# Attention and mixing layer on eight cores: start of the loads, order of the second sequence's loads, order of the last stage's loads, place of the key norms

### Which function is being tuned?

```python
# x: (16, 2048, 2048) float32, one layer
def attn(h):                                   # h = layernorm(x)
    q = rmsnorm(h @ Wqa, q_w) @ Wqb            # 1536 latents -> 16 heads x (128 + 64)
    ckv = h @ Wkva                             # 512 latents + 64 shared key columns
    kv = rmsnorm(ckv[..., :512], kv_w) @ Wkvb  # 16 heads x (128 keys + 128 values)
    q_pe, k_pe = rope(q[..., 128:]), rope(ckv[..., 512:])
    p = softmax(causal([q_nope, q_pe] @ [k_nope, k_pe].T * 192 ** -0.5))
    return (p @ v) @ Wo
x = x + attn(layernorm(x))
h = layernorm(x)
x = x + einsum('btd,rde->bte', h, factors) / sqrt(8) + bias   # 8 factors of 2048 x 2048
```

### What does the change do?

Four x tiles are loaded at the start, the third and fourth into `rq` and `sinR`, which are not in use yet; the identity has a semaphore of its own; the rotation tables come in a first quarter and the rest. TensorE turns tiles 2 and 3 right behind the first unit. In the reload of the second sequence the latents `ckv` go behind the four groups of `qa`, `rq`, `cosR`, `sinR`. In the last stage the factors go ahead of later x tiles. The norm of the rotated keys (`kpnorm`) moves from before the fill and its step 8 to steps 3 and 14, with VectorE's parts.

```diff
 def tensor_program(e):
-    e.wait_ge(s_const, 80)
+    e.wait_ge(s_id, 16)
+def x_tile(k):
+    return {2: rq, 3: sinR}.get(k, xs[k % 2])
+def wait_x(e, k):
+    if k in (2, 3):
+        e.wait_ge(s_xf[k - 2], 16)
+    else:
+        e.wait_ge(s_x[k % 2], 16 if k < 2 else 16 * (k // 2))
 def tensor_krot(e, gi):
+    if gi == 0:
+        e.wait_ge(s_const, 64)
 def tensor_first_groups(e):
     tensor_unit(e, 0, 0)
+    for k in range(2, 4):
+        for g in range(4):
+            tensor_turn1(e, k, g)
     tensor_unit(e, 0, 1)
     tensor_kpe(e, 0)
-    for g in range(4):
-        tensor_turn1(e, 2, g)
     tensor_sumk(e, 0)
-    for g in range(4):
-        tensor_turn1(e, 3, g)
     tensor_unit(e, 1, 0)
 def tensor_heads(e):
-    tensor_kpnorm(e, 0)
...
-            if n == -1 and s == 8:
-                tensor_kpnorm(e, 1)
+            if n == -1 and s in (3, 14):
+                tensor_kpnorm(e, 0 if s == 3 else 1)
 def vector_program(e):
-    e.wait_ge(s_const, 80)
 def vector_kpe(e, gi):
     if gi == 0:
         e.wait_ge(s_tab, 32)
+    elif gi == 2:
+        e.wait_ge(s_tab2, 32)
 def vector_ckv(e, gi, u):
+    if gi == 0 and u == 0:
+        e.wait_ge(s_const, 64)
 def vector_heads(e):
-    e.memset(kpeT1[64:65, :], -1.0)
-            if n == -1 and s == 4:
+            if n == -1 and s == 8:
                 vector_kpmax(e, 0)
+            if n == -1 and s == 10:
                 e.wait_ge(s_kpl, 16)
                 vector_kpsq(e, 1)
-            if n == -1 and s == 12:
+            if n == -1 and s == 16:
                 vector_kpmax(e, 1)
+                e.memset(kpeT1[64:65, :], -1.0)
 def scalar_program(e):
-    e.wait_ge(s_const, 80)
 def sync_program(e):
-    sync_x1(e, 0)
-    sync_x1(e, 1)
-    e.dma_start(out=ident[:], in_=identc[:]).then_inc(s_const, 16)
+    e.dma_start(out=ident[:], in_=identc[:]).then_inc(s_id, 16)
+    for k in range(4):
+        sync_x1(e, k)
 def sync_proj(e):
-    for k in range(2 * NG - 2):
-        e.wait_ge(s_ln1, k + 1)
-        sync_x1(e, k + 2)
-        if k == 1:
-            e.dma_start(out=cosR[:], in_=cosc[:]).then_inc(s_tab, 16)
-            e.dma_start(out=sinR[:], in_=sinnc[:]).then_inc(s_tab, 16)
+    e.dma_start(out=cosR[:, 0:512], in_=cosc[:, 0:512]).then_inc(s_tab, 16)
+    e.wait_ge(s_ln1, 4)
+    e.dma_start(out=sinR[:, 0:512], in_=sinnc[:, 0:512]).then_inc(s_tab, 16)
+    e.wait_ge(s_wa[3], 16)
+    sync_x1(e, 4)
+    sync_x1(e, 5)
+    e.wait_ge(s_wa[6], 16)
+    e.dma_start(out=cosR[:, 512:S], in_=cosc[:, 512:S]).then_inc(s_tab2, 16)
+    e.dma_start(out=sinR[:, 512:S], in_=sinnc[:, 512:S]).then_inc(s_tab2, 16)
+    for k in range(6, 2 * NG):
+        e.wait_ge(s_ln1, k - 1)
+        sync_x1(e, k)
 def sync_second(e):
-    e.wait_ge(s_v, 4 * NH)
-    for g in range(4):
-        sl = slice(g * 512, (g + 1) * 512)
-        e.dma_start(out=ckv_v[:, :, sl], in_=ckv_s[:, :, sl]).then_inc(s_ckl[g], 16)
     for g in range(4):
         sl = slice(g * 512, (g + 1) * 512)
         e.wait_ge(s_q_ev, 4 * (NH - 1) + g + 1)
...
         e.dma_start(out=sinR[:, sl], in_=sr_s[:, sl]).then_inc(s_qal[g], 16)
+    e.wait_ge(s_v, 4 * NH)
+    for g in range(4):
+        sl = slice(g * 512, (g + 1) * 512)
+        e.dma_start(out=ckv_v[:, :, sl], in_=ckv_s[:, :, sl]).then_inc(s_ckl[g], 16)
 def sync_last(e):
-    for i in range(3):
-        sync_x(e, i)
-    sync_ot(e, 1)
+    sync_x(e, 0)
     e.dma_start(out=biasb[:], in_=fbias[:]...).then_inc(s_bb, 16)
     for g in range(1, 4):
         e.dma_start(out=f_g[g][:]..., in_=f_s[:, g * 512:(g + 1) * 512]...).then_inc(s_fl[g], 16)
+        if g == 1:
+            sync_x(e, 1)
+    sync_ot(e, 1)
+    sync_x(e, 2)
```

More of the change, by code:

```diff
@@ L188, in build_nc @@
     sem = lambda name: nc.alloc_semaphore(name=name)
-    s_const = sem("const"); s_cc = sem("cc"); s_tab = sem("tables")
+    s_id = sem("ident"); s_const = sem("const"); s_tab2 = sem("tables2")
+    s_xf = [sem("xfirst2"), sem("xfirst3")]; s_cc = sem("cc"); s_tab = sem("tables")
     s_x = [sem("xload0"), sem("xload1")]
@@ L776, in vector_stats @@
     def vector_stats(e, k):
-        e.wait_ge(s_x[k % 2], 16 * (k // 2 + 1))
+        wait_x(e, k)
         e.wait_ge(s_mv1, k)
@@ L781, in vector_stats @@
             e.bn_stats(out=bsta[:, g * 6:(g + 1) * 6],
-                       in_=xs[k % 2][:, g * 512:(g + 1) * 512]).then_inc(s_bs1, 1)
+                       in_=x_tile(k)[:, g * 512:(g + 1) * 512]).then_inc(s_bs1, 1)
         e.wait_ge(s_bs1, 4 * k + 4)
@@ L789, in vector_norm @@
             e.wait_ge(s_tL, 4 * (k - 1))
-        e.tensor_scalar(out=ln1_bf[k % 2][:], in0=xs[k % 2][:], scalar1=mva[:, 0:1],
+        e.tensor_scalar(out=ln1_bf[k % 2][:], in0=x_tile(k)[:], scalar1=mva[:, 0:1],
                         scalar2=rs1[:, 1:2], op0=ALU.subtract, op1=ALU.mult).then_inc(s_ln1, 1)
@@ L1142, in scalar_first_groups @@
         scalar_square(e, 0, 0)
+        for k in range(2, 4):
+            for g in range(4):
+                scalar_turn1(e, k, g)
         scalar_square(e, 0, 1)
-        for g in range(4):
-            scalar_turn1(e, 2, g)
         scalar_rk(e, 0)
-        for g in range(4):
-            scalar_turn1(e, 3, g)
         scalar_square(e, 1, 0)
@@ L1280, in sync_x1 @@
         sq, tt = tile_of(k)
-        e.dma_start(out=xs[k % 2][:], in_=x_in[sq, tt * 128:(tt + 1) * 128, :]).then_inc(s_x[k % 2], 16)
+        landed = s_xf[k - 2] if k in (2, 3) else s_x[k % 2]
+        e.dma_start(out=x_tile(k)[:], in_=x_in[sq, tt * 128:(tt + 1) * 128, :]).then_inc(landed, 16)
     def sync_proj(e):
-        for k in range(2 * NG - 2):
-            e.wait_ge(s_ln1, k + 1)
-            sync_x1(e, k + 2)
-            if k == 1:
-                e.dma_start(out=cosR[:], in_=cosc[:]).then_inc(s_tab, 16)
-                e.dma_start(out=sinR[:], in_=sinnc[:]).then_inc(s_tab, 16)
+        e.dma_start(out=cosR[:, 0:512], in_=cosc[:, 0:512]).then_inc(s_tab, 16)
[10 more added lines that the diff above has]
+            sync_x1(e, k)
     def sync_second(e):
-        e.wait_ge(s_v, 4 * NH)
-        for g in range(4):
-            sl = slice(g * 512, (g + 1) * 512)
-            e.dma_start(out=ckv_v[:, :, sl], in_=ckv_s[:, :, sl]).then_inc(s_ckl[g], 16)
         for g in range(4):
```

### What does the profiler show before the change?

One profiled execution on the slowest core, in us unless ns is written; L12 is line 12 of the kernel. 1 busy time (PEld: TensorE's weight loads), 2 busy tenths in 40 slices (PEclk: granted clock), 3 DMA queues, 4 the chain that ended last, 5 costly groups with the idle time before them and its releaser, 6 DMA issues.

```text
span 3183.9 us, 62549 instructions; the slowest of 8 cores (3171.3 to 3183.9 us)
## 1 busy us (share of the span) xinstructions
PE 3053.8 (96%) x22360; PEld 1847.0 (58%) x22360; DVE 1401.3 (44%) x2894; ACT 1193.8 (37%) x1793; POOL 361.6 (11%) x354
## 2 busy tenths in 40 slices
PE   5999999799999999989999999999899999999998
PEld 4999999455555555545555555555444444444444
DVE  3454544454545545534555455454233333333332
ACT  2333333155565555645565655656111100110010
POOL 0111100011111101100111101100111111111111
PEclk8999999999999999999999999999999999999999
DMA  9333543266666667696667666632822322223221
GB/s 206 108 130 114 122 97 64 37 115 122 128 135 127 128 122 129 132 232 136 120 124 138 124 128 123 132 71 65 268 93 93 106 93 80 93 93 106 93 80 53
DMA packets 106932, 370.88 MB, mean 116 GB/s; under 512 B 8528, under 2 KB 53584, under 8 KB 75792
## 3 DMA queue, kind: packets, MB, share of 16 engines
q0 software_dynamic: 39776, 212.36, 34.8%
q1 hardware_dynamic: 66864, 154.52, 14.5%
HBM read 340.63 MB, written 78.91 MB: 132 GB/s over the span
## 4 chain that ended last, share of the span: by engine, by line
PE 87%; DVE 4%; issue 3%; SPq 3%; DMA 3%; ACT 1%; DVEq 0%; ACTq 0%
PE psA L366 14%; PE psB L743 14%; PE psA L716 13%; PE psB L552 9%; PE psB L649 7%; PE psA L631 6%; PE psA L629 6%; PE psB L516 5%; PE psB L580 4%; PE psB L495 3%; SPq L1302 2%; DMA sinR<-sinnc 1%; PE psB L731 1%; PE psB L538 1%; PE psB L389 1%
## 5 line engine op out<-in xcount | busy, mean ns | idle before, releaser
L1223 ACT ACTIVATE ptpool<-psA 128x1024 bf16<-128x1024 f32 (+2 forms) x640 | 573.3, 896 | 554.2 <-PE psA L631 549.3
L743 PE MATMUL psB<-f_g,ln2T 128*128 128x512 bf16 x2048 | 452.9, 382 | 9.2 <-DMA f_g<-f_s 7.5
L716 PE MATMUL psA<-act,otp 128*128 128x512 bf16 x2048 | 453.7, 380 | 1.4 <-ACT otT L1212 1.1
L629 PE MATMUL psA<-QnT,KnT 128*128 128x512 bf16 (+3 forms) x1280 | 438.3, 347 | 0.0
L631 PE MATMUL psA<-QpeT,kpeT 65*128 65x512 bf16 (+3 forms) x1280 | 432.9, 348 | 0.0
L552 PE MATMUL psB<-act,wqbnh 128*128 128x512 bf16 x1536 | 395.0, 380 | 23.4 <-DVE QnT L919 14.1
L366 PE MATMUL psA<-ln1T,wa_bf 128*128 128x256 bf16 x3584 | 409.5, 273 | 0.0
L366 PEld LDWEIGHTS psA<-ln1T,wa_bf 128*128 128x128 bf16 x3584 | 348.5, 98 | 39.4
L649 PEld LDWEIGHTS psB<-Vh,ptpool 128*128 128x128 bf16 x4352 | 288.3, 97 | 135.5 <-issue 47.5
L649 PE MATMUL psB<-Vh,ptpool 128*128 128x129 bf16 x4352 | 352.5, 220 | 10.1 <-DVE ptpool L986 3.1
L743 PEld LDWEIGHTS psB<-f_g,ln2T 128*128 128x128 bf16 x2048 | 201.3, 98 | 255.4 <-issue 17.6
(11 more groups left out here) (111 smaller groups left out, 3092.4 us busy)
## 6 DMA issues: line engine op xcount, KB each, us to landing
acc_f<-fac POOLq DMA_DIRECT2D x128, 1024.0 KB, 8.6
xs<-x SPq DMA_DIRECT2D x32, 1024.0 KB, 5.9
xr<-x SPq DMA_DIRECT2D x32, 1024.0 KB, 5.5
out<-xr SPq DMA_DIRECT2D x32, 1024.0 KB, 4.1
ot_s<-otT SPq DMA_DIRECT2D x32, 512.0 KB, 4.4
otp<-ot_s SPq DMA_DIRECT2D x15, 1024.0 KB, 8.3
wqbnh<-wqbn POOLq DMA_DIRECT2D x32, 384.0 KB, 5.9
wo_s<-wo POOLq DMA_DIRECT2D x16, 512.0 KB, 6.1
```

Of the source, the lines that this page charges most:

```text
L629: e.matmul(out=psA[:, so + col:so + col + wd], lhsT=KnT[hb][:, kt * 128:(kt + 1) * 128], rhs=QnT[hb][:, q0:q0 + wd], start=(col != 256), s ...
L716: ins = e.matmul(out=psA[:, g * 512:(g + 1) * 512], lhsT=ot[:, hh, (i % 2) * 128:(i % 2) * 128 + 128], rhs=wo_v[:, g, hh, :], start=(hh == ...
L743: ins = e.matmul(out=psB[:, g * 512:(g + 1) * 512], lhsT=ln2T[i % 2][:, kb * 128:(kb + 1) * 128], rhs=f_g[g][:, kb * 512:(kb + 1) * 512], ...
L1223: e.activation(out=ptpool[:, po:po + w], in_=psA[:, so:so + w], func=AF.Exp).then_inc(s_pt, 1)
```

### How fast was the old version?

| | |
|---|---|
| median of 3 runs | 3183.02 us (3181.71 to 3353.11) |
| the profiled execution's own time | 3185.43 us |
| its span, slowest core | 3183.9 us (cores 3171.3 to 3183.9) |
| PE busy | 3053.8 us (96%) |
| DVE / ACT / POOL busy | 1401.3 / 1193.8 / 361.6 us (44 / 37 / 11%) |
| chain that ended last | PE 87%, DVE 4%, issue 3%, SPq 3%, DMA 3%, ACT 1% |
| DMA, mean over the span | 370.88 MB, 116 GB/s |

### What was predicted before the run?

TensorE was taken to bound the kernel, so only its waits could be gained and new ones cost in full. The terms -18 - 6 - 6 - 9 + 43 made about +4 us: 3187 us, range 3164 to 3206.

### What happened to the run time?

The kernel now needs 1.0% more time.

The changed kernel takes 3213.31 us (median of 3 runs, 3212.85 to 3218.3), 30 us more than before: ratio 1.0102, 95% interval 1.0073 to 1.0131. Its profiled execution took 3212.85 us, with a span of 3211.3 us on the slowest core (cores 3199.7 to 3211.3).

A forecast was written before the change was run, and what follows sets the result against it.

The forecast's parts named there:

- the keys' start near 1441 us: Fill of head 16: keys need the latents, last in a full queue, so TensorE stands about 41 us.
- The start was to give 18 us: Kernel start: four x tiles up front, no wait for constants and a quarter of the tables give about 18 us.
- the 15 us of waits: Kernel start: about 5 us off the first turn and 10 off TensorE's other waits for normalized tiles and evictions.
- The 3 us of the clock: Kernel start: 3 us off the slow clock, 0.61 between 40 and 60 us with the DMA engines full.
- The key norms, 6 us: Around the fill: moving the key norms takes most of waits of 4.8 and 4.1 us, say 6.
- The factors, 6 us: Last stage: factors ahead of later x tiles take most of a 7.5 us wait, say 6.
- The queries' waits, 9 us: Second sequence: TensorE's waits for the queries, 8.7 us in all, would vanish; counted as 9 in the sum.
- The clock, 2 us: Second sequence: besides standing about 41 us for the latents, TensorE loses about 2 more to the clock.

### Why was the prediction wrong?

The main cause of the measured outcome, 30 us slower, is the order of the second sequence's reload: with the latents, from which the keys are made, behind the queries' loads in a queue that was full, TensorE stood 38.6 to 47.1 us, by core, before the first keys of head 16. With that order alone put back the kernel took 3179 us in place of 3213. This step the prediction had. It put the keys' start near 1441 us, 41 us of idle time and a net loss of 34 us in the heads; the keys began at 1438.98, the idle time was 47.1 us on the slowest core, since TensorE had run dry at 1391.84 and not near 1400 as forecast, and the stretch of the heads, from the first scores to the first output projection, grew by 37.5 us.

The forecast was 3187 us and the kernel took 3213, outside the range that ended at 3206. Point by point:

- **The start was to give 18 us. This is the step that failed.** On the slowest cores the projections ended 3.7 us later instead, so this term alone was wrong by some 22 us, most of the 26 us by which the forecast of the kernel's change was off (30 against 4). Of what it counted the 15 us of waits nearly came: the waits for normalized tiles and evictions fell from 34.4 to 21.0 us (22.9 + 11.5 to 18.6 + 2.4). The 3 us of the clock did not: from 40 to 60 and from 60 to 80 us it was granted 0.61 and 0.88 before, 0.69 and 0.71 after. What failed is that the first rotation's wait for its tables was put at nothing, since only a quarter of them had to be loaded and the wait for the constants at the start was gone. But the four constants (`perm`, `maskT`, `qlnw`, `kvlnw`) now stood behind four x tiles and ahead of the tables in SyncE's queue. Beside the weight loads that queue moved one packet for each packet of the weights (138 and 138 in 6.2 us), so a constant of 2 KB took 6.6 us, nearly as long as a quarter table of 256 KB (7.1), and the four took 27.3. The sine quarter landed at 68.0 us and the first rotation waited 23.4 us, which ate the gain. With the four constants, 72 KB in all, issued ahead of the x tiles that wait was 2.3 us and the kernel took 3196.85 us, 16.5 us less. The projections then ended 14.9 us earlier than in the kernel before (medians of the eight cores): most of the forecast's 18 us was there, behind that order.
- **The key norms, 6 us**: the stretch from the last projection to the first scores became 6.2 us shorter. The waits of 4.8 and 4.1 us fell to 1.3 and nothing, though the values now wait up to 7.5 us (2.8 before) behind VectorE's maximum of 2.29 us and a fill of 1.76 us.
- **The factors, 6 us**: the wait fell from 7.5 to 2.0 us, and the last stage became 7.6 us shorter.
- **The queries' waits, 9 us**: gone, but while those loads landed TensorE stood idle for the latents; with the latents first again these waits came back, 9.0 us.
- **The clock, 2 us**: granted 0.50 in the idle stretch and 0.81 in the ten microseconds after it; its share was not taken apart.

With both orders set right, latents first and constants first, the kernel took 3160.75 us, 0.8% less than before (0.6 to 1.0%). That is near what the forecast's gains without the queries' add up to (18 + 6 + 6 = 30 us; measured 25, against 3186.09 us of the kernel before in the same series). So the change as a whole had two faults, both in the order of loads and neither in their bytes.

### What carries over to other kernels?

Read a queue as a queue: before a load is moved behind others, find when its first user starts and when the queue will have drained, and compare. Beside a stream of large loads from another queue count a small load by its rows first, not by its bytes, and issue small constants before that stream begins. And when one wait of a chain is taken away, work out the next one in the same way before the gain is written down.

### What did the runs show of the hardware that was not expected?

While the casting weight loads ran, SyncE's queue and GpSimd's moved packets one for one (138 to 138, 135 to 136, 120 to 118) where SyncE's queue had several loads waiting, so 2 KB in 128 rows took 6.6 us. Ahead of that stream the same load landed 2.8 us after its issue. Where a load was alone in SyncE's queue, the sine quarter with the constants issued first, it was 152 packets to 280 over its 15.15 us. In the reload of the second sequence the ratio was not one to one: 9705 packets of SyncE's queue against 1153 of GpSimd's between 1368 and 1440 us, with the time shared 52.9% to 45.4%. There SyncE's packets held 1.2 KB on average (11.20 MB / 9705), GpSimd's 5.5 (6.30 MB / 1153), and GpSimd's loads of the factors add to their destination; what sets the ratio was not tried.
